# Last mixture of experts: node and gate tags read two tiles ahead, in a ring of four

**Trace summary.** The page is one execution under the profiler, slowest core; times in us unless marked ns, Lnnn a source line. Parts: engine busy times, 40 slices in busy tenths (PEclk is TensorE's granted clock), DMA queues, the critical chain, the costliest instruction groups (busy, mean ns, idle before and its releaser), DMA issues. The chain is left out here.

```text
span 4910.7 us, 42551 instructions
## 1 busy us (share of the span) xinstructions
PE 3448.8 (70%) x14988; PEld 2407.8 (49%) x14988; DVE 1967.0 (40%) x3764; ACT 676.6 (14%) x1219; POOL 2602.8 (53%) x1958
## 2 busy tenths in 40 slices
PE   4534000798989619579898999899999259926883
PEld 3423000344434517468765445787565148825662
DVE  8967000232343577530295840345111453421114
ACT  0000000001444403200121001000333100002220
POOL 2887888566666566467640056774777300043331
PEclk9999999999999859789999999999999679958996
DMA  8224554552221239544202420343112124226674
GB/s 332 1 15 103 150 149 93 151 146 45 8 18 1 33 83 225 136 139 153 76 1 98 154 85 5 115 154 109 35 35 54 60 96 149 97 69 162 172 180 107
DMA packets 412204, 490.40 MB, mean 100 GB/s; under 512 B 226130, under 2 KB 343122, under 8 KB 400268
## 3 DMA queue, kind: packets, MB, share of 16 engines
q1 hardware_dynamic: 208414, 346.73, 21.8%
q0 software_dynamic: 175488, 38.05, 10.5%
q10 hardware_dynamic: 28136, 103.44, 5.5%
HBM read 340.10 MB, written 147.69 MB: 99 GB/s over the span
## 5 line engine op out<-in xcount | busy, mean ns | idle before, releaser
L375 POOL DMA_INDIRECT attention_edges_by_digit<-arena x562 | 615.4, 1095 | 568.0 <-DVEq L368 338.4
L735 POOL DMA_INDIRECT edge_weights<-arena x392 | 656.4, 1674 | 371.2 <-DMA edge_weights<-arena 206.3
L735 POOL DMA_INDIRECT edge_counts<-arena x392 | 628.8, 1604 | 225.1 <-issue 135.9
L1055 DVE TENSOR_TENSOR arena<-arena 128x2500 f32<-128x2500 uint16 (+2 forms) x128 | 345.9, 2702 | 596.9 <-PE L0g_sum_sum L990 181.9
L990 PE MATMUL L0g_sum_sum<-arena 125*128 125x500 f32 (+1 forms) x700 | 265.9, 541 | 414.9 <-DVE arena L1055 414.9
L1418 PE MATMUL L0g_mlp_out<-arena 128*128 128x500 f32 (+1 forms) x1008 | 384.4, 544 | 55.7 <-DVE arena L1372 43.1
L990 PEld LDWEIGHTS L0g_sum_sum<-arena 125*128 125x128 f32 x700 | 125.0, 191 | 551.4 <-DVE arena L1055 415.0
L2522 POOL DMA_INDIRECT arena<-gat_src_rows,arena x282 | 271.8, 964 | 141.3 <-issue 141.3
L1418 PEld LDWEIGHTS L0g_mlp_out<-arena 128*128 128x128 f32 x1008 | 181.8, 192 | 258.3 <-issue 245.4
L994 PE MATMUL L2g_sum_sum<-arena 125*125 125x256 f32 x1250 | 272.0, 381 | 12.8 <-DVE arena L1055 12.8
L994 PE MATMUL L3g_sum_sum<-arena 125*125 125x256 f32 x1250 | 271.9, 381 | 11.7 <-DVE arena L1055 11.7
(11 more groups left out here) (452 smaller groups left out, 5268.4 us busy)
## 6 DMA issues: line engine op xcount, KB each, us to landing
arena<-edge_counts SPq DMA_DIRECT2D x240, 625.0 KB, 5.0
arena<-in_L_ffn_w SPq DMA_DIRECT2D x84, 512.0 KB, 5.1
edge_weights<-arena ACTq DMA_DIRECT2D x25, 1562.5 KB, 5.4
edge_counts<-arena ACTq DMA_DIRECT2D x24, 1562.5 KB, 34.4
arena<-edge_weights SPq DMA_DIRECT2D x30, 1250.0 KB, 5.6
arena<-in_L_ffn_expert_w SPq DMA_DIRECT2D x90, 256.0 KB, 2.9
arena<-tagged_rows_by_expert SPq DMA_DIRECT2D x40, 258.0 KB, 2.9
tagged_rows_by_expert<-arena SPq DMA_DIRECT2D x6, 1562.5 KB
```

The source lines that it names most:

```text
L375: pool.indirect_dma_start(table, bass.IndirectOffsetOnAxis(ap=self.slot[k][:, t:t + 1].bitcast(U32), axis=0), self.rec[k][:, t:t + 1], Non ...
L735: pool.indirect_dma_start(self.tables[k], bass.IndirectOffsetOnAxis(ap=self.idx[:, t:t + 1].bitcast(U32), axis=0), self.val[:, t:t + 1], N ...
L1055: dve.tensor_tensor(cells[:, k % n_f, 0:w], raw[:, k % n_raw, 0, 0:w], raw[:, k % n_raw, 1, 0:w], ALU.add).then_inc(converted, 1)
```

**Starting point.**

| | us |
|---|---|
| median of 3 runs | 4924.74 (4913.21 to 4931.83) |
| the profiled execution's own time | 4912.46 |
| its span | 4910.7 |
| L1900, gate times result: starts of the first and the last of 40 | 4458.1 and 4834.5 |
| one L1900, one L1898 | 0.69 each |
| L1866, indirect add: one on GpSimd; issue to landing, min/median/max | 1.55; 3.6/5.8/7.4 |
| stretch 4600 to 4650: PE busy, DVE busy, POOL busy | 40.93, 9.27, 15.52 |
| stretch 4600 to 4650: DMA share, GB/s | 0.76, 187 |
| last layer norm, VectorE busy, stretch 4850 to 4911 | 41.37 |

**Task.**

```python
gate_logits = x @ gate_w + gate_b
topk_vals, topk_idx = jax.lax.top_k(gate_logits, K)          # K = 2
topk_w = jax.nn.softmax(topk_vals, axis=-1)
h = jax.nn.relu(jnp.einsum('bsh,ehf->bsef', x, w1) + b1)
expert_out = jnp.einsum('bsef,efh->bseh', h, w2) + b2
sel = jnp.take_along_axis(expert_out, topk_idx[:, :, :, None], axis=2)
moe = jnp.sum(topk_w[..., None] * sel, axis=2)
y = x + moe                                                   # then a layer norm
```

**Change tried.**

`node_at`, `gate` and `pad` get four buffers each in place of two. VectorE reads the tags of tile t+2 before it waits for the products of tile t and writes its results; before it takes a ring place again it waits for the adds of four tiles earlier. Its hardware loop over pairs of tiles becomes 40 tiles written out. The programs of SyncE, TensorE and ScalarE are the same; GpSimd takes its addresses from the ring.

```diff
--- before.py
+++ after.py
@@ -1684,7 +1684,7 @@
     bl_sb = [a.take(D) for _ in range(2)]
     xs = [a.take(2, D if tags is None else D + 2) for _ in range(2)]
     if tags is not None:
-        node_at, gate, pad = [a.take(2, dtype=I32) for _ in range(2)], [a.take(2) for _ in range(2)], [a.take(2) for _ in range(2)]
+        node_at, gate, pad = [a.take(2, dtype=I32) for _ in range(4)], [a.take(2) for _ in range(4)], [a.take(2) for _ in range(4)]
     xt = [a.take(DK, PAIR_TILE) for _ in range(2)]
     hid = [[a.take(units, PAIR_TILE) for _ in range(2)] for s in layers]
     res = [a.take(2, D) for _ in range(2)]
@@ -1864,7 +1864,7 @@
                         pool.wait_ge(tags.added, t * 32)
                     for s in range(2):
                         pool.indirect_dma_start(
-                            tags.totals, bass.IndirectOffsetOnAxis(ap=node_at[h][:, s:s + 1].bitcast(U32), axis=0),
+                            tags.totals, bass.IndirectOffsetOnAxis(ap=node_at[t % 4][:, s:s + 1].bitcast(U32), axis=0),
                             res[h][:, s, :], None, compute_op=ALU.add).then_inc(tags.added, 16)
 
                 for t in range(tiles):
@@ -1879,38 +1879,36 @@
             if tags is not None:
                 dve.sem_inc(read, 1)
 
-                def tag(t, h, turn):
-                    dve.wait_ge(rows[h], turn * 16 + 16)
-                    dve.tensor_scalar(pad[h], xs[h][:, :, D], 0.5, None, ALU.is_lt).then_inc(step, 1)
-                    dve.tensor_copy(gate[h], xs[h][:, :, D + 1]).then_inc(step, 1)
+                def tag(t):
+                    h, r = t % 2, t % 4
+                    if t >= 4:
+                        dve.wait_ge(tags.added, (t - 3) * 32)
+                    dve.wait_ge(rows[h], t // 2 * 16 + 16)
+                    dve.tensor_scalar(pad[r], xs[h][:, :, D], 0.5, None, ALU.is_lt).then_inc(step, 1)
+                    dve.tensor_copy(gate[r], xs[h][:, :, D + 1]).then_inc(step, 1)
                     dve.wait_ge(step, t * 4 + 2)
-                    dve.tensor_tensor(pad[h], pad[h], tags.pads, ALU.mult).then_inc(step, 1)
+                    dve.tensor_tensor(pad[r], pad[r], tags.pads, ALU.mult).then_inc(step, 1)
                     dve.wait_ge(step, t * 4 + 3)
-                    dve.tensor_tensor(node_at[h], pad[h], xs[h][:, :, D], ALU.add).then_inc(step, 1)
+                    dve.tensor_tensor(node_at[r], pad[r], xs[h][:, :, D], ALU.add).then_inc(step, 1)
                     dve.wait_ge(step, t * 4 + 4)
                     dve.sem_inc(read, 1)
 
-                def gated(t, h, turn, more=True, waits=True):
-                    dve.wait_ge(last_weights[h], turn * 32 + 32)
+                def gated(t):
+                    h = t % 2
+                    dve.wait_ge(last_weights[h], t // 2 * 32 + 32)
                     dve.wait_ge(last_done, t + 3)
-                    if waits:
+                    if t >= 2:
                         dve.wait_ge(tags.added, (t - 1) * 32)
                     dve.tensor_tensor(res[h], ps_o[:, h, :, :], across(bl_sb[h], 2), ALU.add).then_inc(biased, 1)
                     dve.wait_ge(biased, t + 1)
-                    dve.tensor_tensor(res[h], res[h], over(gate[h], D), ALU.mult).then_inc(written, 1)
-                    if more:
-                        if waits is not None:
-                            dve.wait_ge(tags.added, t * 32)
-                        tag(t + 1, 1 - h, turn + h)
-
-                tag(0, 0, 0)
-                gated(0, 0, 0, waits=None)
-                gated(1, 1, 0, waits=False)
-                with dve.Fori(1, turns - 1) as i:
-                    for h in range(2):
-                        gated(i * 2 + h, h, i)
-                gated(tiles - 2, 0, turns - 1)
-                gated(tiles - 1, 1, turns - 1, more=False)
+                    dve.tensor_tensor(res[h], res[h], over(gate[t % 4], D), ALU.mult).then_inc(written, 1)
+
+                tag(0)
+                tag(1)
+                for t in range(tiles):
+                    if t + 2 < tiles:
+                        tag(t + 2)
+                    gated(t)
                 return
 
             def finish(t, i, h):
```

**Predicted.** The prediction took a loop through VectorE, SyncE and the loads to bound the stage, not an engine. At 9.0 us per tile, 0.65 less, times 39, it saved 26 us, giving 4898 us, range 4878 to 4917.

**Effect.** The kernel now needs 0.99% less time.

The changed kernel takes 4874.67 us (median of 4 runs, 4867.36 to 4881.11), the kernel before 4923.42 us (median of 4 runs): ratio 0.9901, 95% interval 0.9878 to 0.9925, 49 us less. The forecast was 4898 us, range 4878 to 4917: the direction came, and the gain is nearly twice the 26 us that were forecast.

A forecast was written before the change was run, and what follows sets the result against it.

The forecast's parts named there:

- the stage is bound by a loop from VectorE's results through SyncE's loads back to the first layer: Stage of about 4440 to 4840 us: no engine bounds it; results release loads the first layer needs, 20.9 us per two tiles.
- this is worth about 1.1 us per two tiles: Weight loads behind the results: issued earlier by tag reading (0.8 us, less SyncE's own needs) plus row issue (0.5).
- the wait for rows goes, but most of it turns into a wait for the weights: TensorE before transposes: rows no longer wait for results, but the weights still follow them, so most of the wait stays.
- the slow pass of the first layer (5.41 us): First layer on TensorE: 5.41 us against 4.1 on average, should partly heal with less idling; no separate size given.
- TensorE's idle time of 115.9 us before transposes: TensorE before transposes: 115.9 us idle for rows, taken as a sign that a loop, not an engine, bounds the stage.
- GpSimd's adds have room down to about 8 us per tile: Adds on GpSimd, two times 1.55 us plus a landing: waited mostly for VectorE, so room down to about 8 us.
- The prediction's other side: Bunched loads lengthen landings of adds and weights; GpSimd's chain bounds at over 9.7 us per tile, kernel 4935 us; slower 0.05.
- The sum, 0.65 us per tile and 26 us in all: Whole stage: 9.0 us per tile estimated, 0.65 less than before, times 39, all on the path: 26 us.

**Why the prediction was wrong.**

**The main cause of the gain is that the row load left its place ahead of the weights in the burst of loads that the results release; reading the tags early had no measurable worth as long as the rows kept that place.** Before, the 258 KB of rows could be issued only after the tags of a tile had been read, and the tags were read behind the results; so the rows were the first of five loads released by the results, at the head of the burst. After the change they stand at its tail, behind the first layer's weights. With the changed kernel and a spare load of 258 KB at the head, for which nobody waits, the time was 4950.85 us; with the same load at the tail it was 4864.41 us, and the kernel before took 4918.22 us beside them on the same chip. And with the tags early but the row load held until the results are written, the kernel took 4938.58 us against 4927.37: all of the gain lost.

In one turn of each timeline the loads ahead of the first layer (258 + 512 + 128 + 512 KB) took 9.24 us from the first issue to the start of the layer, 153 KB per us; after the change 512 + 128 + 512 KB took 7.77 us, 148 KB per us.

| kernel | results end to issue of first-layer weights | to the start of the layer (lowest to highest) | slow first-layer passes of 40 | us per tile | ratio |
|---|---|---|---|---|---|
| before | 3.68 | 9.68 (8.96 to 11.25) | 8 | 9.65 | 1 |
| changed | 2.08 | 8.02 (7.63 to 9.97) | 3 | 8.53 | 0.9901 |
| tags early, rows held | 2.71 | 10.12 (9.19 to 12.66) | 19 | 10.26 | 1.0029 |
| spare load at the head | 2.86 | 11.28 (9.50 to 13.52) | 20 | 10.45 | 1.0059 |
| spare load at the tail | 2.19 | 7.70 (7.21 to 9.69) | 2 | 8.35 | 0.9902 |

(The two times are medians in us over the 37 turns of the profiled execution in which results release weights for a later first layer; a pass is the first layer of one tile, and a slow one took over 5 us where most took 3.6 to 3.7. The ratio is to the kernel before run beside it.)

The Trainium skill, page "DMA: Bandwidth & Descriptors", section "Queues, rings and completion order", says that each DMA engine takes the descriptors of SyncE's queue in ring order. By that rule a load delays those issued behind it and not those ahead: the trace agrees, with a median of 11.28 us to the layer with the load at the head and 7.70 us with it at the tail.

Step by step:

- *That the stage is bound by a loop from VectorE's results through SyncE's loads back to the first layer, and that reading tags ahead shortens it.* Right: the median of that path went from 9.68 to 8.02 us, and the forecast direction came. The turn that the prediction took for its loop (10.06 us, and 20.9 us for two tiles) had a slow pass and was longer than most; two tiles took 19.3 us on average.
- *That this is worth about 1.1 us per two tiles, from the tag reading and the row issue.* This is the step that failed: the term was priced by issue times alone, too low, and the 258 KB less ahead of the weights were named without a number. The weights were issued 1.60 us sooner and the layer started 1.66 us sooner (medians). By the numbers of the change alone the earlier issue would seem to be the whole of it, but the experiments say otherwise: with the tags early and the rows held, the weights were issued 0.97 us sooner than before and the layer started 0.44 us later; and from that kernel to the changed one, where the rows leave the head, the issue came only 0.63 us sooner and the layer 2.10 us sooner. An estimate from the 153 KB per us puts the bytes alone at 1.7 us. How the 1.66 us divide between the 258 KB, the row issue (0.54 us) and the tag reading (the first load is issued 0.82 us after the results before, 0.14 after the change) was not isolated.
- *That the wait for rows goes, but most of it turns into a wait for the weights.* It failed too: the wait for rows fell by 15.0 us (115.9 to 100.9), and the wait for the weights did not grow but fell by 15.9 us (57.4 to 41.5). Which share of the gain the transposes' own waits for rows had was not isolated; that they are not needed for a loss is shown by the kernel with the spare load at the head, whose transposes wait for no rows in the loop.
- *That the slow pass of the first layer (5.41 us) "should partly heal".* It was right in direction and left without a price. Of 40 passes 8 were slow before and 3 after, and the group's busy time fell by 8.4 us, from 162.3 to 153.9. With longer waits there were more: 19 slow passes with the rows held and 20 with the spare load at the head. The length of the wait does not decide it alone: in the kernel before, slow passes in the loop came after waits of 1.86 to 2.33 us, while one pass after a wait of 3.33 us took 3.73 us.
- *That TensorE's idle time of 115.9 us before transposes shows a wait for rows in the loop.* A misreading of a sum. 101.8 us of it are one wait, ahead of the first tile of the stage, as the timeline of the kernel before shows; some 14 us belonged to the loop, and the changed kernel has that first wait still (100.9 us).

```profile
4440.06 1.12 PE L1757 MATMUL L3f_t<-ident,arena 128*128 128x128 f32 x4 [101.78 <-DMA arena<-tagged_rows_by_expert]
```

- *That GpSimd's adds have room down to about 8 us per tile.* They had: the results came 8.53 us apart, and 8.35 with the spare load at the tail. But the adds have begun to count: of GpSimd's idle time, 121.0 us ended with the landing of its own adds (15.7 before), and the operation that adds the bias waited 67.4 us for them (59.0 before). The prediction's other side, landings so long that the kernel ends at 4935 us, did not come.
- *The sum, 0.65 us per tile and 26 us in all.* Measured 9.65 - 8.53 = 1.12 us per tile, 43.9 us in the stage and 49 us in the kernel. On TensorE 15.9 us of it are shorter waits for weights, 15.0 shorter waits for rows and 8.4 faster first layers.

The written-out loop (ratio 1.0003 when it alone was made) and the ring of four with the tags still behind the results (0.9992) have no share in it that can be measured. The distance of two tiles has none either: with the tags read one tile ahead of the results the ratio was 0.9916. Why holding the rows ends slightly slower than the kernel before stays open; there the layer starts 0.44 us later and 19 passes are slow against 8.

**What to carry to other kernels.**

When one event releases several loads on a queue, price each by its bytes and its place: what the next wait needs goes first, what is needed a tile later goes last, and a load can stand last only if nothing behind that event gates it. Look for small readers (here four VectorE operations of 0.16 us on two columns) that hold a large buffer until late, since they decide where its next load may stand. And split an idle sum of a group into its waits before it is put to a loop: one long wait at the start of a stage can be most of it. Take the length of a turn from many turns, too: the one shown before the change was 10.06 us, the median 9.68.

**What the runs showed of the hardware that was not expected.**

- The place of 258 KB in a burst was worth 86 us, its presence at the tail nothing that can be measured. With the spare load at the tail the loads and adds moved 234 GB/s from 4500 to 4750 us, against 199 in the changed kernel and 177 in the kernel before, at a DMA share of 0.94 against 0.82 and 0.72, and the kernel was as fast as without it.

```profile
4500.00:4750.00 250.00, 226.52 (x1072) 189.24 (x1071) 56.98 (x178) 73.18 (x150) 92.84 (x60) 1.00 0.94 234
```

- TensorE's clock fell within the loop, tile by tile. In the kernel before, a first layer that began after waits of 1.73 us for rows and then 2.30 us for weights ran its first 2.7 us at a granted clock of 0.62, between 1.2 and 2.4 GHz, and took 5.41 us; its neighbour without a wait had 1.00 and took 3.63.

```profile
4652.90:4656.60 3.70, 3.66 (x17) 2.85 (x16) 1.85 (x6) 1.43 (x4) 1.55 (x1) 1.00 0.04 3
...
4664.70:4667.40 2.70, 2.69 (x8) 2.21 (x9) 0.00 (x0) 0.47 (x1) 2.40 (x2) 0.62 0.57 145
```

  The Trainium skill, page "TensorE: Matmul & The Clock Gate", section "HAM oscillation — how this bites in real kernels", tells of such a loop, in which waits for DMAs between batches of matmuls throttle the engine again and again; the traces here agree, with 8 slow passes of 40 before and 20 with the load at the head.
- The next limit shows already. In the kernel with the load at the tail (8.35 us per tile) GpSimd waits at nearly every tile for its own adds to land, and VectorE's tag reading waits for them too (L1878 the adds, L1899 the tags; us in total, times, longest):

```profile
POOL rows_and_results L1878 <- DMA rows_and_results<-arena: 174.9, 35, 6.5
DVE arena L1899 <- DMA rows_and_results<-arena: 65.0, 33, 2.6
```

  Before the change GpSimd waited for VectorE at 37 of 40 tiles. How far below 8.35 us a tile could go with another form of the adds was not tried.
